# First queries chunk by chunk with the scores between, weight making moved among steps, last rows stored in halves

**Profiler page.** The page is one execution under the profiler, slowest core; times in us unless marked ns, Lnnn a source line. Parts: engine busy times, 40 slices in busy tenths (PEclk is TensorE's granted clock), DMA queues, the critical chain, the costliest instruction groups (busy, mean ns, idle before and its releaser), DMA issues.

```text
span 2265.1 us, 33277 instructions
## 1 busy us (share of the span) xinstructions
PE 2227.8 (98%) x10562; PEld 1867.3 (82%) x10562; DVE 1373.1 (61%) x2535; ACT 1057.5 (47%) x2296; POOL 1388.6 (61%) x981
## 2 busy tenths in 40 slices
PE   8999999999999999999999999899999999999999
PEld 6888888788888888788888888678888888888887
DVE  4772574777777778877777777522876345453532
ACT  3232133666667767666766666522333323331000
POOL 1320553688888889788888888665564363364210
PEclk9999999999999999999999999999999999999999
DMA  6766674777788888877877878587564454452111
GB/s 247 272 225 220 237 250 176 219 243 242 253 247 243 248 247 258 257 248 238 254 245 248 243 249 259 164 310 268 183 202 153 162 186 165 150 187 82 47 47 47
DMA packets 299757, 476.72 MB, mean 210 GB/s; under 512 B 23553, under 2 KB 195873, under 8 KB 299681
## 3 DMA queue, kind: packets, MB, share of 16 engines
q1 hardware_dynamic: 285600, 440.12, 60.3%
q10 hardware_dynamic: 13312, 33.56, 3.7%
q0 software_dynamic: 768, 2.10, 0.2%
HBM read 303.70 MB, written 171.98 MB: 210 GB/s over the span
## 4 chain that ended last, share of the span: by engine, by line
PE 85%; DMA 4%; POOL 3%; DVE 3%; SPq 2%; ACT 2%; issue 1%; ACTq 0%; POOLq 0%; DVEq 0%
PE ps L242 20%; PE ps L243 20%; PE ps L244 20%; PE ps L792 8%; PE ps L793 8%; PE ps L794 8%; DMA sq_scratch<-scores 3%; SPq L444 1%; POOL q_t L1596 1%; POOL rope_tmp L1536 1%; PE ps L816 1%; ACT probs L970 1%; POOL s_buf L1536 0%; DVE rows L1431 0%; DMA pt_raw<-sq_scratch 0%
## 5 line engine op out<-in xcount | busy, mean ns | idle before, releaser
L242 PE MATMUL ps<-act_t,wq_t 128*128 128x512 f32 x1280 | 501.7, 392 | 1.2 <-DVE wq_t L1136 0.6
L243 PE MATMUL ps<-act_t,wq_t 128*128 128x512 f32 x1280 | 501.0, 391 | 0.0
L244 PE MATMUL ps<-act_t,wq_t 128*128 128x512 f32 x1280 | 499.4, 390 | 0.0
L1614 POOL TENSOR_TENSOR b_parts<-wraw,b_parts 128x512 fp32r<-128x512 f32 x112 | 197.7, 1766 | 262.7 <-ACT b_parts L1010 262.7
L792 PE MATMUL ps<-b_parts,a_parts 128*128 128x512 f32 x896 | 349.3, 390 | 2.8 <-POOL b_parts L1614 1.3
L1596 POOL TENSOR_TENSOR q_t<-pt_raw,q_t 128x1024 fp32r<-128x1024 f32 x124 | 300.3, 2422 | 82.2 <-ACT q_t L988 80.3
L794 PE MATMUL ps<-b_parts,a_parts 128*128 128x512 f32 x896 | 348.7, 389 | 0.0
L793 PE MATMUL ps<-b_parts,a_parts 128*128 128x512 f32 x896 | 348.6, 389 | 0.0
L1315 DVE TENSOR_TENSOR a_parts<-xring,a_parts 128x1024 fp32r<-128x1024 f32 x112 | 149.6, 1335 | 306.9 <-ACT a_parts L1005 306.9
L1005 ACT ACTIVATE a_parts<-xring 128x1024 fp32r<-128x1024 f32 x112 | 118.7, 1060 | 391.8 <-PE ps L794 387.3
L1536 POOL TENSOR_TENSOR rope_tmp<-rope_tmp 128x512 f32<-128x512 f32 x144 | 193.4, 1343 | 150.6 <-DVE rope_tmp L1147 149.9
(11 more groups left out here) (133 smaller groups left out, 4373.6 us busy)
## 6 DMA issues: line engine op xcount, KB each, us to landing
sq_scratch<-scores SPq DMA_DIRECT2D x124, 512.0 KB, 4.8
pt_raw<-sq_scratch SPq DMA_DIRECT2D x496, 128.0 KB, 3.1
xring<-left_scratch SPq DMA_DIRECT2D x112, 512.0 KB, 3.9
left_scratch<-s_buf SPq DMA_DIRECT2D x64, 640.0 KB, 4.9
wraw<-in_L_xattn_Wq SPq DMA_DIRECT2D x64, 512.0 KB, 4.7
wraw<-in_L_xattn_Wo SPq DMA_DIRECT2D x64, 512.0 KB, 4.8
v_scratch<-kv_t ACTq DMA_DIRECT2D x32, 512.0 KB, 3.2
k_scratch<-kv_t ACTq DMA_DIRECT2D x32, 512.0 KB, 4.9
```

The lines of the kernel that those rows point to most:

```text
L242: eng.matmul(dst, lh, rh, start=(k == first), stop=False)
L243: eng.matmul(dst, lh, rl, start=False, stop=False)
L244: mm = eng.matmul(dst, ll, rh, start=False, stop=(k == last))
L1614: pool.tensor_tensor(b_parts[:, s % 2, 1, :], wraw[s % 2][:, 0:NW], b_parts[:, s % 2, 0, :].bitcast(F32), ALU.subtract).then_inc(right_lo, 1)
```

**Old kernel.**

- time, median of 3 runs: 2266.22 us (2265.88 to 2270.08)
- profiled execution: 2266.87 us, span 2265.1 us
- mean granted TensorE clock: 0.996 of full speed
- TensorE busy: 2227.8 us, 98%
- VectorE busy: 1373.1 us, 61%
- GpSimd busy: 1388.6 us, 61%
- ScalarE busy: 1057.5 us, 47%
- chain that ended last: PE 85%, DMA 4%, POOL 3%, DVE 3%

**Reference program.**

```python
def _L0_xattn_ref(query, key, value, position_ids, src_mask, Wq, Wk, Wv, Wo):
    q = (query @ Wq).reshape(nb, q_len, H, D).transpose(0, 2, 1, 3)
    k = (key @ Wk).reshape(nb, q_len, KVH, D).transpose(0, 2, 1, 3)
    v = (value @ Wv).reshape(nb, q_len, KVH, D).transpose(0, 2, 1, 3)
    q = q * cos + _rotate_half(q) * sin
    k = k * cos + _rotate_half(k) * sin
    k, v = jnp.repeat(k, GROUPS, axis=1), jnp.repeat(v, GROUPS, axis=1)
    scores = jnp.einsum('bhqd,bhkd->bhqk', q, k) / jnp.sqrt(jnp.float32(D))
    attn = jax.nn.softmax(jnp.where(mask == 0, -1e9, scores), axis=-1)
    x = jnp.einsum('bhqk,bhkd->bhqd', attn, v)
    return x.transpose(0, 2, 1, 3).reshape(nb, q_len, H * D) @ Wo

def _L0_ffn_ref(x, qweight, qzeros, scales, bias):
    W = _dequantize(qweight, qzeros, scales)      # 4-bit, groups of 128
    return jnp.matmul(x2d, W) + bias

x = x + _L0_xattn_ref(_layernorm(x), ctx_4096, ctx_4096, pos, mask, Wq, Wk, Wv, Wo)
x = x + _L0_ffn_ref(_layernorm(x), qweight, qzeros, scales, bias)
```

**Modification.** The first four query tiles are made in the order (0,0), (1,0), (0,1), (1,1) in place of (0,0), (0,1), (1,0), (1,1), and the first scores stand ahead of the fourth tile's product and wait for two tiles, not three. The remainder of head 0's next weights goes from GpSimd to VectorE. The weights of the feed-forward's eight layers are made at steps 25, 28, 34, 37, 40, 43, 54, 57 in place of 25, 28, 31, 34, 37, 40, 43, 46 (the remainder one step later). The last row tile is stored as two halves of its columns.

```diff
-FIRST_TILES = ((0, 0), (0, 1), (1, 0), (1, 1))
 TILES = ((0, 0), (1, 0), (0, 1), (1, 1))
+        DENSE_AT = (25, 28, 34, 37, 40, 43, 54, 57)
@@ sync
             for r in range(16):
-                sp.wait_ge(ffn_added, 2 * r + 2)
-                sp.dma_start(o_rows[row_tile(r)], rows[:, r, :]).then_inc(out_stored, 16)
-            sp.wait_ge(out_stored, 16 * 16)
+                if r < 15:
+                    sp.wait_ge(ffn_added, 2 * r + 2)
+                    sp.dma_start(o_rows[row_tile(r)], rows[:, r, :]).then_inc(out_stored, 16)
+                else:
+                    for n in range(2):
+                        sp.wait_ge(ffn_added, 2 * r + n + 1)
+                        sp.dma_start(o_rows[row_tile(r)][:, n * NW:(n + 1) * NW], rows[:, r, n * NW:(n + 1) * NW]
+                                     ).then_inc(out_stored, 16)
+            sp.wait_ge(out_stored, 17 * 16)
@@ tensor, score
                 if first:
-                    pe.wait_ge(q_lo, 3)
+                    pe.wait_ge(q_lo, 2)
@@ tensor
-            for m, (j, c) in enumerate(FIRST_TILES):
-                if m == 1:
+            for m, (j, c) in enumerate(TILES):
+                if m == 2:
                     pe.wait_ge(x_lo, TT)
...
                 if m >= 2:
                     pe.wait_ge(q_rot, m - 1)
+                if m == 3:
+                    pe.wait_ge(kv_lo, UNITS_A)
+                    score(0, 0, first=True, fresh=True)
                 products(pe, ps[:, BK_Q + m % 2, :], lambda k: [wq_t[:, j, k, l, :] for l in range(2)],
...
-            pe.wait_ge(kv_lo, UNITS_A)
-            score(0, 0, first=True, fresh=True)
@@ scalar
-            query_hi(FIRST_TILES[0], 0)
-            head_hi(0, 10 * 16, (q_done, 2))
-            query_hi(FIRST_TILES[1], 1)
-            query_hi(FIRST_TILES[2], 2)
+            query_hi(TILES[0], 0)
+            query_hi(TILES[1], 1)
+            head_hi(0, 10 * 16, (q_done, 3))
+            query_hi(TILES[2], 2)
...
-                if s >= 26 and s % 3 == 2 and s < 50:
-                    dense_hi((s - 26) // 3)
+                if s - 1 in DENSE_AT:
+                    dense_hi(DENSE_AT.index(s - 1))
@@ vector
-                query_rot(m % 2, FIRST_TILES[m][1], m, first=(m == 0))
+                query_rot(m % 2, TILES[m][1], m, first=(m == 0))
             masked(0, 0, 0, fresh=True)
+            next_head_lo(0, 19)
             inverse_sum(0, 0)
...
-                if 25 <= s < 49:
-                    if s % 3 == 1:
-                        dense_full((s - 25) // 3)
-                    if s % 3 == 2:
-                        dense_lo((s - 26) // 3)
+                if s in DENSE_AT:
+                    dense_full(DENSE_AT.index(s))
+                if s - 1 in DENSE_AT:
+                    dense_lo(DENSE_AT.index(s - 1))
@@ gpsimd
-                query_lo(FIRST_TILES[m], m)
-                if m == 0:
-                    head_lo(0, 19)
+                query_lo(TILES[m], m)
```

More of the change, by code:

```diff
@@ L1586, in query_lo @@
                                    ALU.subtract).then_inc(q_lo, 1)
[L1588 to L1591, removed]
             def turned_lo(G, u8):
```

**Outcome.** About level: a run takes 0.35% less time than it did.

| | before | after |
|---|---|---|
| time, median of 7 runs | 2267.08 us (2265.88 to 2271.43) | 2259.46 us (2258.06 to 2262.94) |
| ratio | | 0.9965 (0.9956 to 0.9975) |
| profiled execution, span | 2266.87, 2265.1 us | 2258.06, 2256.3 us |
| TensorE busy | 2227.8 us | 2223.7 us |
| mean granted TensorE clock | 0.996 | 0.998 |

The changed kernel is 0.35% faster, 0.9965 x 2267.08 us being 7.9 us less (5.7 to 10.0). The forecast was 4.1 us less. The measured 2259.46 us lies inside the forecast's range of 2258.8 to 2266.0 us, near the lower end. Between the two profiled executions the span falls by 8.8 us; the one of the changed kernel was the fastest of its seven runs. TensorE's busy time falls by 4.1 us though it does the same matmuls (10562 in both records), so this part is clock; the other 4.7 us is time in which it stood idle.

The account below looks back on a forecast made before the run. The prediction took TensorE to bound the kernel, busy 2227.8 of 2265.1 us. Gains of 2.5 + 1.0 + 0.6 = 4.1 us, taken from 2266.2 us, gave 2262.1 us, range 2258.8 to 2266.0 us.

Parts of the forecast that it names:

- The entry: At attention's entry, TensorE's idle gaps of 1.70 and 1.10 us before scores go, except perhaps 0.3 us; gain 2.5 us.
- The product's end: Where TensorE waits 0.8 us on the rows' additions and 0.3 us on a left remainder, moved weight work gains about 1.0 us.
- The last store: At the kernel's end, the 512 KB store lands 2.6 us after issue; half the bytes should save 0.6 us.
- The sum, 4.1 us: Over the whole kernel, gains of 2.5, 1.0 and 0.6 us add up to 4.1 us, or 0.18%.
- within 0.2%: Outcome for the whole kernel's time: a change of no more than 0.2%, given chance 0.55; faster by more got 0.40.
- The clock: Whole kernel, strongest way to slower: TensorE granted 0.993, not 0.996, would cost 6.8 us, ending at 2268.9 us; slower 0.05.

**Why the prediction was right in direction and its sum too small.**

The main cause of the gain is the new order at attention's entry with the work moved off GpSimd there. Put alone into the kernel before, it made it 4.5 us faster (2.0 to 7.3). The other two parts alone, the moved weight work and the last store in halves, made it 2.5 us faster (0 to 5.0). These intervals overlap, so that the entry is the larger part rests on the waits in the traces as well: 2.2 us there, 1.1 and 0.6 us in the other places. The sum of the two runs, 7.0 us, answers to the whole change: 7.9 us (5.7 to 10.0) when first measured and 5.7 us (2.7 to 8.4) when measured again. The forecast of 4.1 us lies below the first interval and inside the second. The forecast time, 2262.1 us, was 2.6 us above the measured 2259.46 us, which lies inside the stated range.

**The entry, forecast 2.5 us: right, 2.2 us.** The forecast took two idle gaps before scores, 1.70 and 1.10 us, and left 0.3 us of the first. In the changed kernel 0.59 us of the first stays and the second is gone. TensorE was busy 31.2 of 34 us between 366 and 400 us in all three traces with the old entry, and 33.4 us in the four with the whole of the new one. The reason was right too: GpSimd's weight remainder of 2.40 us stood ahead of the second tile's sum, and the fourth tile was rotated only behind the first masks. The forecast told only half of the first: before, the scores waited for the third tile, and the weight remainder held that one up by way of the second, as VectorE could rotate the third only when GpSimd had finished the second (383.78 us; the rotation started at 383.88 us). Most of it needs no scores ahead of the last tile: with the new order of tiles alone and the scores put back behind the fourth product TensorE was busy 33.15 us there. That kernel then waits 0.72 us for the remainder that VectorE now makes, before the next query; the changed kernel does not.

**The product's end, forecast 1.0 us: right, 1.1 us.** The waits of 0.8 and 0.3 us at the second product's end are gone. In all five traces with the moved weight work TensorE is busy 190.00 of 190 us between 1560 and 1750 us; in the three without it is 188.92, 188.12 and 188.81. In the one with 188.12 us the wait on the row additions was 1.9 us, and the clock was 0.83 over the 10 us around it, another 1.4 us (0.17 of 8.12 us busy). So 1.1 us is the lower end of what this part is worth.

**The last store, forecast 0.6 us: right, 0.6 us.** It landed after 2.0 us where the whole row had taken 2.6 us, and from the last addition's start to the end it took 3.1 to 3.2 us in every trace with halves and 3.7 to 3.8 us in every one without.

**The sum, 4.1 us: too small; this is the step that missed.** Its three terms measured 3.9 us together. It put at nothing all that hangs on them, without a reason, and so made "within 0.2%" the likeliest outcome, with 0.55, where 0.35% came (0.25% when measured again, with an interval that has 0.2% in it). What was left out can lie in two things.

- *The first group behind the entry.* SyncE's queue sends each unit's probabilities out and back in program order between other transfers. In the kernel before it was behind there: it waited only 1.9 us for VectorE from 400 to 460 us, its copies came late, and TensorE stood idle 3.3 us and lost 1.6 us of clock between 436 and 480 us. The longest of these waits, 2.43 us, ran by way of GpSimd, which stood 2.98 us until SyncE's store of the output sums had landed and only then finished the next query tile. In both traces of the changed kernel SyncE waited 7.0 and 6.2 us for VectorE, and 0.6 and 0.5 us were lost. That the late queue is the cause of such losses is shown: with four loads moved out of that stretch, and nothing of the change in it, the kernel before lost nothing there and was 5.9 us faster (3.2 to 8.6). That the new entry frees the queue is not shown. Three traces ran the new entry with the same work up to the projection, and they lost 0.6, 0.5 and 4.3 us; two ran the old entry, and they lost 4.9 and 2.0 us. The two good traces are also of the fastest of seven and the second fastest of twelve runs of the changed kernel, and moving the four loads in it as well still won 4.1 us by the medians (2267.00 to 2262.89 us), more than those traces leave to win there.
- *The clock.* Of the 8.8 us between the two profiled executions 4.1 us is busy time of the same matmuls at a lower clock; the drops seen stood behind waits, as at 452 us. The forecast used the mean clock only as a danger, for the slower side. It went the other way, 0.996 to 0.998. Little of that shows in the timed runs: their mean clock was 0.9973 for the kernel before and 0.9978 with the entry alone on one chip, 0.99753 and 0.99775 for the kernel before and the whole change on the other, and 0.0002 to 0.0005 of 2265 us is 0.5 to 1.1 us.

The fixed parts make 2.2 + 1.1 + 0.6 = 3.9 us. The remaining 1.8 to 4.0 us of the two measurements have no shown cause; how they divide between the first group, later waits on copies, the clock and plain scatter stays open. The rest of the two profiled traces does not all point one way. From 840 to 950 us the changed kernel lost 1.4 us less (104.66 of 110 us busy at clock 1.00, against 106.47 at 0.97), and from 1400 to 1470 us it lost 2 us more (58.86 of 70 us busy at clock 0.93, against 59.72 at 0.95).

**What to carry to other kernels.**

Add up the idle gaps that a change removes, and then ask what hangs on them: which queue runs behind in the next stretch, and what that queue waits for. Here a DMA-issuing queue that hardly waits for its producer was the sign of a late one: in the four traces where it waited 2.4 us or less in 60 us, TensorE lost 2.0 to 4.9 us behind it, and in the four where it waited 6.2 us or more, 0.6 us at most. Moving four loads out of its stretch was worth 5.9 us, and reordering the engines at the entry 4.5 us, with intervals that overlap. When TensorE waits for an engine, look at what that engine waited for: here the last link was a store that had to land before its buffer was written again. One profiled execution is one draw: the same work lost 0.5 us in one trace and 4.3 us in another. A term of 1 us can be read from a trace of a kernel whose runs scatter by 10 us, but not from its median.

**What the runs showed of the hardware that was not expected.**

- The same kernel's time spread from 2265.07 to 2276.49 us over 33 runs, with the mean clock of each between 0.995 and 0.998; in the traces the loss in one stretch of 44 us varied from 0 to 4.9 us, and stores of 512 KB near it took from about 3 to 8 us to land.
- The clock fell after short waits: after gaps of 1.2 and 2.8 us between starts of matmuls within 8 us, TensorE ran at the 1.2 GHz level for about 3.4 us and lost 1.6 us more (granted clock 0.57 from 452 to 456 us). In the changed kernel the stretch from 904 to 916 us had 4 us idle and kept clock 1.00. So the same length of idle time is not always followed by a drop.
- VectorE's remainder of 128x1024 into wq_t took from 1.2 to 2.3 us, so its cost in a sum is a range.
